# Local attention: logits contracted over a head group's own 32 partitions

### What does this kernel compute?

```python
def _L0_attn_ref(x, w_qkv, w_out, b_out):       # H = 16, W = 64, Dh = 8
    ...
    q, k, v = (qkv[:, :, 0], qkv[:, :, 1], qkv[:, :, 2])
    qb = q.reshape(B, nb, W, H, Dh)
    kn = _neighborhood(k, nb)
    vn = _neighborhood(v, nb)
    logits = jnp.einsum('bnqhd,bnkhd->bhnqk', qb, kn) * scale
    ...
    logits = jnp.where(valid[None, None], logits, NEG)
    attn_local = jax.nn.softmax(logits, axis=-1)
    out_local = jnp.einsum('bhnqk,bnkhd->bnqhd', attn_local, vn).reshape(B, N, H, Dh)
    kg = k[:, ::W]
    vg = v[:, ::W]
    lg = jnp.einsum('bnhd,bghd->bhng', q, kg) * scale
    attn_g = jax.nn.softmax(lg, axis=-1)
    out_global = jnp.einsum('bhng,bghd->bnhd', attn_g, vg)
    out = (out_local + out_global).reshape(B, N, C)
    return out @ w_out + b_out

x = x + _L0_attn_ref(_layernorm(x), ...) + _L0_ffn_ref(_layernorm(x), ...)   # first layer
x = x + _L1_attn_ref(_layernorm(x), ...) + _L1_ffn_ref(_layernorm(x), ...)   # second layer
```

### Which lines change?

`qe` is no longer made for 16 heads but for four: copy j holds, in each group of 32 partitions, the queries of the j-th head of that group. Its mask `qmask4` is the sum of the four masks of heads j, j + 4, j + 8 and j + 12, made by two additions on GpSimd after the other masks. The logits matmul of head 4g + h reads the partitions 32g to 32g + 31 of copy h and of the keys, in place of all 128.

```diff
 def emit_local_masks(nc, pool, m, maskA, maskB, done):
...
+    nc.gpsimd.tensor_tensor(m.qmask2[:], m.qmask[:, 0:2 * Q0], m.qmask[:, 2 * Q0:4 * Q0], ALU.add).then_inc(done, 1)
+    pool.wait_ge(done, 15)
+    nc.gpsimd.tensor_tensor(m.qmask4[:], m.qmask2[:, 0:Q0], m.qmask2[:, Q0:2 * Q0], ALU.add).then_inc(done, 1)
+    pool.wait_ge(done, 16)
     nc.gpsimd.memset(m.mask[0:W, 0, 0:W // 2], -MASKED).then_inc(done, 1)
     nc.gpsimd.memset(m.mask[W:P, 4, P - W // 2:P], -MASKED).then_inc(done, 1)
-    pool.wait_ge(done, 16)
+    pool.wait_ge(done, 18)
     nc.gpsimd.memset(m.vp[:], 0.0).then_inc(done, 1)
-    pool.wait_ge(done, 17)
+    pool.wait_ge(done, 19)
...
-        qe = sb("qe", [P, 2, H0, P])
+        qe = sb("qe", [P, 2, Q0, P])
...
-                nc.gpsimd.tensor_tensor(qe[:, u, :, :], bc(m.qT[:, cols], 1, H0), bc(m.qmask[:], 2, P), ALU.mult).then_inc(front, 1)
+                nc.gpsimd.tensor_tensor(qe[:, u, :, :], bc(m.qT[:, cols], 1, Q0), bc(m.qmask4[:], 2, P), ALU.mult).then_inc(front, 1)
...
-                        last = nc.tensor.matmul(bS[g % 2][w * W:(w + 1) * W, h * P:(h + 1) * P], qe[:, u, Q4 * g + h, w * W:(w + 1) * W],
-                                                kw[:, u, w * W:w * W + P], start=False, stop=True, skip_group_check=True)
+                        last = nc.tensor.matmul(bS[g % 2][w * W:(w + 1) * W, h * P:(h + 1) * P], qe[32 * g:32 * g + 32, u, h, w * W:(w + 1) * W],
+                                                kw[32 * g:32 * g + 32, u, w * W:w * W + P], start=False, stop=True, skip_group_check=True)
...
+            m.qmask2 = sb("qmask2", [P, 2 * Q0]); m.qmask4 = sb("qmask4", [P, Q0])
```

### What did one profiled run look like?

The page is one execution under the profiler, slowest core; times in us unless marked ns, Lnnn a source line. Parts: engine busy times, 40 slices in busy tenths (PEclk is TensorE's granted clock), DMA queues, the critical chain, the costliest instruction groups (busy, mean ns, idle before and its releaser), DMA issues. The chain is left out here.

```text
span 2004.5 us, 47147 instructions
## 1 busy us (share of the span) xinstructions
PE 1800.8 (90%) x15172; PEld 1371.9 (68%) x15173; DVE 1654.3 (83%) x3678; ACT 1312.8 (65%) x3629; POOL 500.0 (25%) x669
## 2 busy tenths in 40 slices
PE   5878888888868999999999999999999999979997
PEld 2436666666656777777777777777777777767776
DVE  6887888888878999999999999999999999944445
ACT  1116667666736878778788787887878878743442
POOL 2133334333232121211211212112121121100552
PEclk9988999999968999999999999999999999989998
DMA  2015000000022211212112111121121211130224
GB/s 59 0 33 69 1 0 0 0 0 0 0 85 56 51 30 27 50 29 46 33 26 50 29 37 42 26 50 29 31 46 28 50 29 26 45 90 22 75 69 142
DMA packets 74742, 75.76 MB, mean 38 GB/s; under 512 B 15289, under 2 KB 67138, under 8 KB 70466
## 3 DMA queue, kind: packets, MB, share of 16 engines
q1 hardware_dynamic: 70338, 66.07, 14.5%
q0 software_dynamic: 4352, 9.05, 1.3%
HBM read 22.25 MB, written 18.25 MB: 20 GB/s over the span
## 5 line engine op out<-in xcount | busy, mean ns | idle before, releaser
L1284 DVE TENSOR_REDUCE smin<-psum 128x1 f32<-128x1024 f32 (+7 forms) x512 | 384.2, 750 | 27.2 <-PE psum L1153 23.0
L1366 ACT ACTIVATE prob_long<-psum,smin 128x1024 f32<-128x1024 f32 (+3 forms) x256 | 244.3, 954 | 177.5 <-DVE smin L1284 174.4
L1151 PE MATMUL psum<-ks,qs 128*128 128x512 f32 (+3 forms) x768 | 296.0, 385 | 14.3 <-ACT prob_long L1366 11.9
L655 ACT ACTIVATE prob<-psum,smin 128x128 f32<-128x128 f32 x512 | 183.2, 386 | 144.0 <-DVE smin L604 143.8
L1152 PE MATMUL psum<-ksw,qs 128*128 128x512 f32 (+3 forms) x768 | 257.0, 347 | 0.0
L1162 PE MATMUL psum<-ident,prob_long 128*128 128x128 f32 x1664 | 228.4, 275 | 1.2 <-ACT probT_long L1375 1.2
L802 POOL CAST ws<-wkh 128x128 fp32r<-128x128 f32 x33 | 9.9, 300 | 870.1 <-PE psum L1101 870.0
L1176 PE MATMUL psum<-probT_long,v 128*64 128x256 f32 (+1 forms) x1792 | 193.9, 367 | 0.4 <-ACT probT_long L1375 0.3
L1162 PEld LDWEIGHTS psum<-ident,prob_long 128*128 128x128 f32 x1664 | 177.8, 141 | 12.2 <-issue 10.8
L1292 DVE TENSOR_SCALAR prob_long<-prob_long,recip 128x1024 f32<-128x1024 f32 (+3 forms) x256 | 175.8, 687 | 9.0
L1151 PEld LDWEIGHTS psum<-ks,qs 128*128 128x128 f32 x768 | 145.1, 189 | 54.6 <-ACT prob_long L1366 34.3
(11 more groups left out here) (251 smaller groups left out, 4187.4 us busy)
## 6 DMA issues: line engine op xcount, KB each, us to landing
ksw<-ks SPq DMA_DIRECT2D x66, 512.0 KB, 5.4
rows_of_slots<-zero SPq DMA_DIRECT2D x9, 528.0 KB, 8.1
xg<-rows_of_slots SPq DMA_DIRECT2D x18, 264.0 KB, 2.8
rows<-rows_of_tokens SPq DMA_DIRECT2D x64, 64.0 KB, 5.1
yg<-results_of_tokens SPq DMA_DIRECT2D x16, 256.0 KB, 4.1
rows_of_tokens<-xn SPq DMA_DIRECT2D x8, 256.0 KB, 2.3
out_x<-x SPq DMA_DIRECT2D x8, 256.0 KB, 2.7
results_of_tokens<-ys,dest POOLq DMA_INDIRECT x72, 2.2
```

What stands on the lines that cost most here:

```text
L655: last = nc.scalar.activation(prob[:, h, :], bS[g % 2][:, (h % Q4) * P:(h % Q4 + 1) * P], ACT.Exp, bias=smin[:, h:h + 1], scale=-1.0, accu ...
L1151: nc.tensor.matmul(bS[j % 2][:, o:e], qs[:, u, h, q], ks[:, u, h, o:e], start=True, stop=False, skip_group_check=True)
L1284: nc.vector.tensor_reduce(smin[:, j:j + 1], bS[j % 2][:, 0:(qt + 1) * P], AX.X, ALU.min).then_inc(smin_ready, 1)
L1366: nc.scalar.activation(prob[j % 2][:, j % NP // 2, 0:n], bS[j % 2][:, 0:n], ACT.Exp, bias=smin[:, j:j + 1], scale=-1.0, accum_out=sums[:, ...
```

### How fast was the old version?

| | |
|---|---|
| median of 3 runs | 2003.02 us (2001.16 to 2005.84) |
| the profiled execution | 2006.26 us, its span 2004.5 us |
| PE / PEld busy | 1800.8 us (90%) / 1371.9 us (68%) |
| DVE busy | 1654.3 us (83%) |
| ACT busy | 1312.8 us (65%) |
| POOL busy | 500.0 us (25%) |
| mean granted TensorE clock | 0.972 |
| local attention, first to last logits matmul | 151.1 to 548.7 us |

### Faster or slower?

Run time went down by 2.6%.

The kernel takes 1950.26 us (1949.53 to 1955.33, 4 runs) against 2004.43 us (2001.16 to 2006.11, 4 runs) before: a ratio of 0.9737, 95% interval 0.9715 to 0.9759. It is 54.2 us faster.

A forecast was written before the change was run, and what follows sets the result against it. TensorE was taken as the limit of the local attention, busy 266.36 of 310 us. From 2003 us, 48 us of waits for gpn come off and 0 to 1 us of mask operations is added: 1955 us, range 1940 to 1970 us.

The forecast's parts named there:

- The collision: Local attention: VectorE's gpn, 2.91 us beside GpSimd's 4.05 us qe, is held back 2.48 us; qe at 1.0 us ends before gpn.
- The worth of the wait: Local attention: TensorE's whole wait for gpn is won, 1.41 to 1.62 us in each of 31 periods, 44 to 50 us.
- The clock stays: Logits matmuls in local attention: 16 over 32 rows take 1.09 us as before, and TensorE's granted clock (0.97) stays.
- The sum: Whole kernel: 2003 - 48 + 0 to 1, so 1955 us; the added mask operations cost under 1 us together.
- strongest way to a slower kernel: Logits matmuls over 32 rows cost half as much again: 70 us added against some 48 won, 2025 us; slower 0.04.

### Why was the prediction right, and where it was not?

**The main cause.** GpSimd's long multiply that makes the masked queries (4.05 us in each tile) held back VectorE's multiply `gpn`, which takes two inputs from SBUF: 2.905 us at the median where it needs 0.425, and TensorE waited 50.1 us for it. With the operation a quarter as long, gpn is at 0.425 us and the wait at 0.6 us. With the short operation and the matmuls left over 128 rows the kernel took 1934.34 us against 2003.39 us for the kernel before, measured again beside it: a gain of 69 us. (That run is for timing only, since each of its logits adds up four heads.) Narrowing the matmuls as well gives 16 us of it back, for the measured 1950.26 us.

**The collision: right.** The prediction said that gpn was slow because it overlapped the qe multiply, and that a quarter of it would be over before gpn starts. Four runs bear it out. A GpSimd memset of 2.65 us in place of the lost work, which reads nothing, left the time at 1950.89 us. A GpSimd multiply of 3.02 us in the same place, which reads, took it to 1978.78 us by holding the next two-input multiply of VectorE (2.15 us in place of 0.69). With the long multiply cut into four, no work removed and the matmuls over 128 rows, the kernel took 1942.74 us. And with only the matmuls narrowed and the multiply left long, gpn stayed at 2.904 us. The Trainium skill says the same in "SBUF — State Buffer", section "Who interferes with whom": a VectorE instruction with two SBUF inputs contends with a GpSimd instruction that reads SBUF, and not with one that only writes it. These traces agree, 2.91 us against 0.42 us. It also says that issue order decides who blocks; with that reading multiply in place gpn began 0.01 us ahead of it and took 0.42 us, and the multiply took 3.02 us where its shortest was 2.74.

One detail was off with no harm: a quarter of the work took 1.48 us there and not the 1.0 us I worked out by dividing, since it begins during VectorE's division by the sums. It is 1.03 us where nothing is in its way.

**The worth of the wait: too small.** I took the idle time that the trace shows, 1.41 to 1.62 us a tile, 44 to 50 us. In the 28 tiles from 3 to 30 the slot of gpn fell by 51.0 us, 1.82 each. The better measure stood one line away, in who waited for gpn before the change: the weight loads.

```profile
  PEld psum L731: 57.5, 31
```

That is 1.85 us a wait, against 1.62 us by the matmuls. In the 28 tiles alone the waits of the weight loads add up to 51.3 us and those of the matmuls to 44.7 us, and it is the first that the slot lost: the next work on TensorE begins with a weight load. Beside it the slot behind gpn's fell by 9.6 us, which no row of waits shows: before the change six of the 28 tiles ran that slot at 1.2 GHz after the wait for gpn and took 4.5 us in place of 2.93. Waiting cost TensorE its clock as well as its time. The rest of the 69 us is nearly all in the first three tiles, 36.1 us before and 28.6 us with the short multiply over 128 rows.

**"The clock stays": wrong.** The prediction took the matmuls over 32 rows to cost what those over 128 cost. At full clock they do, 1.09 us for sixteen in either kernel. But the clock is no longer the same. With the short multiply in both, going from 128 rows to 32 took the time from 1934.34 to 1950.26 us: in the first three tiles the granted clock is 0.52 for 39 us with TensorE busy throughout, against 1.00, and these tiles take 44.4 us against 28.6 us. With the long multiply in both, it took the time from 2003.39 to 2056.86 us, at a clock of 0.82 in the stage against 0.97, and 24 of those 28 slots behind gpn's are slow, not six. So narrow matmuls make TensorE slow to get its full clock back, and quick to lose it after a wait. The start of the stage shows both: behind a wait of 1.38 us the first sixteen logits matmuls of the changed kernel took 1.09 us, the next sixteen 1.97 us, and the full clock was back only at 187 us; over 128 rows, behind the same wait, it did not fall. The change took away the waits at the same time, and that is why it paid for the narrow matmuls only once, at the start of the stage.

The Trainium skill, "TensorE: Matmul & The Clock Gate", section "What's actually happening", says that the gate goes by how busy TensorE has lately been. The trace agrees for the waits. It does not agree if busy is read as having matmuls in progress: TensorE was busy for 39.00 of 39 us and stayed at 0.52. Here the width of the contraction counts too, and the measurement decides.

**The sum.** That 1955 us was so near to 1950.26 us is luck, since two misses went against each other: the gain from the shorter multiply was 69 us and not 48, and the cost of the narrow matmuls 16 us and not 0. The prediction's strongest way to a slower kernel was narrow matmuls at half as much again, by reconfiguration or lost overlap of weight loads. At full clock they cost no more (1.09 us for sixteen), but with the waits left in they did make the kernel 53 us slower, through the clock.

**What stays open.** With the short multiply and the matmuls over 64 rows, a kernel for timing only that adds up two heads, the first three tiles took 28.2 us at full clock, like those over 128, so the effect sets in between 64 and 32 rows in this mix of work. Each stage time is from one trace of its kernel, but all four kernels with 32 rows needed 39.6 to 44.4 us for the first three tiles, and the three with the collision gone and 64 or 128 rows 28.2 to 28.6 us. It is not the number of rows that hold values other than zero, since the long multiply in four parts, whose matmuls have 8 such rows of 128, needed 28.6 us. What the clock looks at was not found.

### What carries over to other kernels?

When an operation of VectorE with two SBUF inputs takes several times its shortest time and ends where one of GpSimd ends, the length of that one GpSimd operation is what to cut: by less work, by parts, or by an operation that doesn't read. Price a TensorE wait by the idle time ahead of the weight load, and look for slots at half clock behind it. And before a matmul is narrowed to 32 rows, ask what it does to the clock. The 16 us that it cost here can't be had back by the shorter operation over 128 rows, which adds up four heads in each logit. What can be had is the long multiply in four parts with the matmuls over 128 rows: it keeps the logits as they are and took 1942.74 us, 7.5 us less than the change.

### What did the runs show of the hardware that was not expected?

- A TensorE that is busy all the time can stay at 1.2 GHz: 39.00 of 39 us busy at a granted clock of 0.52, in a stage whose logits matmuls contract over 32 rows; 1.00 over 128 rows and over 64 rows in the same stage.
- Waits and narrow matmuls together cost far more clock than either: 0.82 over the stage with both, 0.97 with the waits alone, 0.95 with the narrow matmuls alone (all of it lost in the first 39 us), 1.00 with neither.
- The hold of GpSimd on VectorE falls on whichever two-input operation comes next. Starting GpSimd's long reading operation 0.01 us behind the start of gpn, and not 1.42 us ahead of it, moved it from gpn to the division of prob, where TensorE waited 24.4 us in all and not 50.1.
